# Graph network kernel: the sigmoid of alpha moved from the head into the batch loop, its row loaded by a transfer of its own

## What was changed

ScalarE's program begins with the square root alone, so only that function's table is loaded in the head. The sigmoid stands behind the first `agg_high` of the batch loop, once on the four columns of alpha and once on the whole row (128x512), which arrives by a new transfer of 256 KB, issued between x tile 3 and the adjacency. VectorE multiplies the row and makes the three sets of columns at the end of batch 1 (`step_columns`), behind the statistics of batch 0 and ahead of `split_f`. TensorE no longer spreads `c_n`, and ScalarE no longer copies it out of the bank. GpSimd's first `pt_scale` moves from batch 0 to batch 1, where there are now two. At the last batch ScalarE takes a root of one column again, which brings that table back ahead of the batch statistics.

```diff
...
@@ -318,6 +318,7 @@
             sp.dma_start(raw[:], weights).then_inc(weights_in, 16)
             for b in range(2, RING):
                 sp.dma_start(x_tile(b), x[b]).then_inc(x_arrived(b)[0], 16)
+            sp.dma_start(c_row[:], alpha_row).then_inc(c_row_in, 16)
             sp.dma_start(A_n[:], adj).then_inc(adj_in, 16)
             for b in range(RING, B):
                 if b == RING:
...
@@ -391,11 +392,10 @@
 
                     pool.wait_ge(agg_split, 1)
                 x_low(b + 2)
-                if b == 0:
+                if b == 1:
                     pool.wait_ge(Ah_ready, T)
                     pool.wait_ge(c_row_ready, 1)
                     pt_scale(0)
-                elif b == 1:
                     pt_scale(1)
                 elif b == 2:
                     pt_scale(2)
...
@@ -432,7 +432,6 @@
 
         @block.scalar
         def _(act):
-            act.activation(al, vec[:, AL:AL + T], ACT.Sigmoid).wait_op(vec_in, 16, GE).then_inc(al_ready, 1)
             act.activation(act_warm, eps, ACT.Sqrt).wait_op(consts_ready, 1, GE)
 
             def x_high(b):
...
@@ -460,8 +459,6 @@
             for t in range(T):
                 act.wait_ge(adj_t_in[t], 16)
                 act.activation(sum_junk[:, t], A_T[:, t], ACT.Copy, accum_out=cs[:, t:t + 1]).then_inc(colsum_ready, 1)
-                if t == 0:
-                    act.activation(c_row[:], bank[3], ACT.Copy).wait_op(c_row_mm, 1, GE).then_inc(c_row_ready, 1)
             act.activation(X_hi[:, 0], x_tile(0), ACT.Copy).wait_op(*x_arrived(0), GE).then_inc(X0_hi_ready, 1)
             act.activation(sd, deg, ACT.Sqrt).wait_op(deg_ready, 1, GE).then_inc(sd_ready, 1)
 
...
@@ -544,6 +541,12 @@
                     x_high(b + 2)
                 if b < B - 1:
                     agg_high(b)
+                if b == 0:
+                    act.activation(al, vec[:, AL:AL + T], ACT.Sigmoid).then_inc(al_ready, 1)
+                    act.activation(c_row[:], c_row[:], ACT.Sigmoid).wait_op(c_row_in, 16, GE).then_inc(al_row_ready, 1)
+                if b == B - 1:
+
+                    act.activation(act_warm, eps, ACT.Sqrt)
                 if b == 1:
                     center_weight()
                 if b >= 1:
...
@@ -691,11 +694,16 @@
             n = linked(dve.tensor_scalar(d_cl, vec[:, DV:DV + 1], 0.0, 1.0, ALU.max, ALU.min).wait_op(vec_in, 16, GE))
             constants_link = linked(dve.tensor_scalar(one_less_diag, vec[:, DG:DG + T], -1.0, 1.0, ALU.mult, ALU.add))
 
-            dve.tensor_scalar(c_n, al, DT * 0.5, None, ALU.mult).wait_op(al_ready, 1, GE).then_inc(c_ready, 1)
             dve.tensor_scalar(wTd[:], wT, d_cl, None, ALU.mult).wait_op(dve_link, n, GE).then_inc(wTd_ready, 1)
             dve.tensor_copy(R_hi[:, 0], ident[:]).wait_op(id_ready, 1, GE)
-            dve.tensor_scalar(c_d, al, -DT * 0.5, 1.0 - DT, ALU.mult, ALU.add).then_inc(c_d_ready, 1)
-            dve.tensor_scalar(c_dn, al, -DT, 1.0 - DT, ALU.mult, ALU.add).then_inc(c_d_ready, 1)
+
+            def step_columns():
+
+                dve.wait_ge(al_row_ready, 1)
+                dve.tensor_scalar(c_row[:], c_row[:], DT * 0.5, None, ALU.mult).then_inc(c_row_ready, 1)
+                dve.tensor_scalar(c_n, al, DT * 0.5, None, ALU.mult).wait_op(al_ready, 1, GE).then_inc(c_ready, 1)
+                dve.tensor_scalar(c_d, al, -DT * 0.5, 1.0 - DT, ALU.mult, ALU.add).then_inc(c_d_ready, 1)
+                dve.tensor_scalar(c_dn, al, -DT, 1.0 - DT, ALU.mult, ALU.add).then_inc(c_d_ready, 1)
 
             def r_powers(k):
 
...
@@ -785,6 +793,7 @@
                 if b >= 1:
                     z_stats(b - 1, 0)
                 if b == 1:
+                    step_columns()
                     split_f()
                 if b == 2:
                     r_powers(3)
...
@@ -1135,8 +1144,6 @@
             wake_clock(2)
             r_power(0)
             wake_clock(1)
-            pe.wait_ge(c_ready, 1)
-            spread(bank[3], c_n).then_inc(c_row_mm, 1)
             r_power(1)
             for t in range(T):
                 pe.wait_ge(adj_t_in[t], 16)
...
@@ -1155,8 +1162,6 @@
                     aggregate(b)
                 if b == 1:
                     pe.wait_ge(W1_ready, 1)
-
-                    pe.wait_ge(c_row_ready, 1)
                 if b == 2:
 
                     pe.wait_ge(dinv_row_ready, 1)
...
@@ -1371,9 +1376,10 @@
         "weights": np.ascontiguousarray(np.concatenate(
             [a["fc_in_w"], a["W1"].T, *a["W2"].T.reshape(-1, P, a["W2"].shape[0])], axis=1)),
     }
+    shared["alpha_row"] = np.ascontiguousarray(np.broadcast_to(a["alpha_train"], (P, nodes)))
     x_tiles = np.ascontiguousarray(x.reshape(batches, tiles, P, P).swapaxes(1, 2)).reshape(batches, P, tiles * P)
     maps = [{"x": np.ascontiguousarray(np.roll(x_tiles, -own * (c + 1), axis=0))} | shared for c in range(NCORES)]
-    order = ("x", "adj_t", "adj", "vectors", "weights")
+    order = ("x", "adj_t", "adj", "vectors", "weights", "alpha_row")
     nc = build_program([(n, list(maps[0][n].shape)) for n in order])
     results = run_bass_kernel_spmd(nc, maps, core_ids=list(range(NCORES))).results
 
```

More of the change, by code:

```diff
@@ L43, in g_slot, with gnn_core @@
     return (STEPS - 2 - j) // 2 if j % 2 == 0 else LEVELS + (STEPS - 1 - j) // 2
-def gnn_core(nc, x, adj_t, adj, vectors, weights, out):
+def gnn_core(nc, x, adj_t, adj, vectors, weights, alpha_row, out):
     B = x.shape[0]
@@ L189, in sem @@
             return ctx.enter_context(nc.semaphore(name))
-        vec_in, weights_in, adj_in = sem("vec_in"), sem("weights_in"), sem("adj_in")
+        vec_in, weights_in, adj_in, c_row_in = sem("vec_in"), sem("weights_in"), sem("adj_in"), sem("c_row_in")
         adj_t_in = [sem(f"adj_t_in{t}") for t in range(T)]
@@ L206, in gnn_core @@
             "Ah0_hi_ready", "Ah_hi_ready", "Ah_ready", "dinv_row_mm", "dinv_row_ready"))
-        al_ready, c_ready, c_row_mm, c_row_ready = (sem(n) for n in (
-            "al_ready", "c_ready", "c_row_mm", "c_row_ready"))
+        al_ready, al_row_ready, c_ready, c_row_ready = (sem(n) for n in (
+            "al_ready", "al_row_ready", "c_ready", "c_row_ready"))
         Pn_scaled, PT_scaled, c_d_ready, eye_scaled = (sem(n) for n in (
```

## What the kernel has to compute

```python
# x [16,512,128], adj [512,512]; stage one
A_norm = A + eye(n)
deg = A_norm.sum(0) + A_norm.sum(1) - diagonal(A_norm)
A_hat = A_norm * rsqrt(deg)[:, None] * rsqrt(deg)[None, :]
agg = einsum('nm,bmd->bnd', A_hat, x)
h = relu(batchnorm(agg @ W1.T + b1))
x = layernorm(x + batchnorm(h @ W2.T + b2))
# stage two, 8 Euler steps
h = x @ fc_in_w.T + fc_in_b
alph = sigmoid(alpha_train)[:, None]
w_eff = w * clip(d, 0, 1) @ w.T
for _ in range(8):
    f = alph * 0.5 * (adj @ h - h) + h @ w_eff - h + x
    h = h + f / 8
out = layernorm(x + h)
```

## Where the time went without the edit

| | before |
|---|---|
| time, median of 3 | 167.15 us (167.11 to 167.16) |
| the profiled execution's own time | 167.46 us |
| its span, slowest core (core 6) | 165.8 us |
| spans of the 8 cores | 164.7 to 165.8 us |
| busy: TensorE / VectorE / ScalarE / GpSimd | 156.7 / 113.1 / 106.9 / 64.2 us |
| share of the ending chain: TensorE / VectorE / ScalarE | 90% / 5% / 1% |

### Its profile

How to read it: one execution, slowest core, us unless ns; L and a number is a source line. 1 busy time by engine, 2 the same in 40 slices (tenths; PEclk the granted TensorE clock), 3 DMA queues, 4 the chain that set the end, 5 groups by cost and what they waited for, 6 DMA issues and landing times.

```text
span 165.8 us, 2465 instructions; the slowest of 8 cores (164.7 to 165.8 us)
## 1 busy us (share of the span) xinstructions
PE 156.7 (94%) x796; PEld 128.4 (77%) x796; DVE 113.1 (68%) x238; ACT 106.9 (64%) x228; POOL 64.2 (39%) x65
## 2 busy tenths in 40 slices
PE   3989999999999999999999999999999999999960
PEld 2868888888888888887766566688789899999950
DVE  2599789975959698788899999889861313301372
ACT  5769799899788888654599999625751213302061
POOL 6160796969999987945100000603300000000000
PEclk9999999999999999999999999999999999999997
DMA  3979832122223000000000000000000000000013
GB/s 36 285 164 277 237 117 63 65 63 63 68 82 110 0 2 0 0 4 0 0 0 0 0 0 4 0 2 0 0 0 4 0 0 0 4 0 0 0 36 95
DMA packets 4044, 7.38 MB, mean 44 GB/s; under 512 B 448, under 2 KB 1216, under 8 KB 3904
## 3 DMA queue, kind: packets, MB, share of 16 engines
q1 hardware_dynamic: 3888, 7.15, 15.5%
q10 hardware_dynamic: 144, 0.07, 0.1%
HBM read 6.69 MB, written 0.52 MB: 44 GB/s over the span
## 4 chain that ended last, share of the span: by engine, by line
PE 90%; DVE 5%; issue 1%; POOL 1%; ACT 1%; DVEq 0%; POOLq 0%
PE banks L1014 48%; PE banks L1080 8%; PE banks L1081 8%; PE banks L1084 8%; PE banks L1192 6%; PE banks L1046 3%; PE banks L1201 2%; PE banks L1238 1%; PE banks L1240 1%; PE banks L1244 1%; PE banks L1097 1%; DVE st_y L990 1%; PE banks L1041 1%; DVE small L717 1%; PE banks L1035 1%
## 5 line engine op out<-in xcount | busy, mean ns | idle before, releaser
L1080 PE MATMUL banks<-Ah_hi,X_hi 128*128 128x512 f32 x56 | 21.8, 390 | 0.0
L1081 PE MATMUL banks<-Ah_lo,X_hi 128*128 128x512 f32 x56 | 21.8, 390 | 0.0
L762 DVE TENSOR_TENSOR ag_lo<-ag,ag_hi 128x512 fp32r<-128x512 f32 x15 | 18.5, 1231 | 4.7 <-ACT ag_hi L490 3.7
L364 POOL TENSOR_TENSOR X_lo<-X_ring,X_hi 128x512 fp32r<-128x512 f32 x12 | 17.4, 1449 | 7.6 <-DVE ag_lo L762 6.2
L766 DVE BATCH_NORM_STATS2 st<-zT 128x6 f32<-128x512 f32 x28 | 19.0, 682 | 0.2 <-ACT zT L497 0.2
L497 ACT ACTIVATE zT<-banks 128x512 f32<-128x512 f32 x32 | 17.5, 594 | 2.5 <-DVE st L776 2.4
L581 ACT ACTIVATE zT<-zT,small 128x1024 f32<-128x1024 f32 (+1 forms) x18 | 18.5, 1086 | 0.4 <-DVE small L813 0.4
L758 DVE TENSOR_TENSOR ag<-banks,dinv_row 128x512 f32<-128x512 f32 x16 | 11.0, 688 | 7.8 <-PE banks L1084 7.3
L968 DVE TENSOR_TENSOR V_lo<-banks,V_hi 128x256 fp32r<-128x256 f32 x12 | 4.7, 423 | 15.6 <-ACT V_hi L655 15.6
L1084 PE MATMUL banks<-Ah_hi,X_lo 128*128 128x512 f32 x56 | 15.0, 389 | 0.0
L655 ACT ACTIVATE V_hi<-banks 128x256 fp32r<-128x256 f32 x12 | 4.4, 385 | 16.1 <-PE banks L1014 16.1
(11 more groups left out here) (216 smaller groups left out, 421.3 us busy)
## 6 DMA issues: line engine op xcount, KB each, us to landing
X_ring<-x SPq DMA_DIRECT2D x14, 256.0 KB, 2.9
A_T<-adj_t SPq DMA_DIRECT2D x4, 256.0 KB, 5.0
A_n<-adj SPq DMA_DIRECT2D x1, 1024.0 KB, 9.1
X_own<-x SPq DMA_DIRECT2D x2, 256.0 KB, 3.9
out<-y_out SPq DMA_DIRECT2D x3, 128.0 KB, 2.5
raw<-weights SPq DMA_DIRECT2D x1, 320.0 KB, 4.7
vec<-vectors SPq DMA_DIRECT2D x1, 73.5 KB, 2.0
out<-y_out ACTq DMA_DIRECT2D x1, 64.0 KB, 2.5
```

The costliest lines, as they stand in the source:

```text
L364: pool.tensor_tensor(X_lo[:, b % 2], x_tile(b), X_hi[:, b % 2].bitcast(F32), ALU.subtract).wait_op(X_hi_ready, b, GE).then_inc(X_split, 1)
L762: dve.tensor_tensor(ag_lo[:, b % 2], ag_32[:, b % 2], ag_hi[:, b % 2].bitcast(F32), ALU.subtract).wait_op(ag_hi_ready, b + 1, GE).then_inc ...
L1080: pe.matmul(bank[b % 2], X_hi[:, b % 2, k], Ah_hi[:, t], start=t == 0, stop=False)
L1081: pe.matmul(bank[b % 2], X_hi[:, b % 2, k], Ah_lo[:, t], start=False, stop=False)
```

## Measured

Slower: a run takes 1.3% more time than it did.

The kernel after the change takes 169.34 us against 167.13 us: a ratio of 1.0132, with a 95% interval of 1.0104 to 1.0159. Both times are medians over four executions, where one after the change, of 190.0 us, is left out, as it fell into a slower state with a lower granted clock on some cores (with it the median is 169.55 us). The kernel is 2.2 us slower, nearly three times what was forecast.

A forecast was written before the change was run, and what follows sets the result against it. Bound by the head's chain to dinv, then by TensorE without a break, 4.08 us a batch. Head -0.15 and loop +1.15 gave +1.0 us, taken as 0.8: 167.95 us, range 166.9 to 168.7.

The forecast's parts named there:

- Without the spread the head wins 0.15 us: Head: the next power, held 0.85 us by the spread, still needs R_lo; only about 0.15 us won, passing to dinv.
- this risk: Head: a longer cold clock, where the spread had kept TensorE busy, would cost more still; no size given.
- The loop's stalls: Batch loop: ScalarE 1.9 us late against room of 1.1 and 0.75 us, so TensorE stalls add 1.15 us.
- Where the stalls fall: Hidden groups of batches 2 and 3: TensorE stalls 0.8 us, then some 0.35 us more, waiting for low parts.
- The discount from 1.0 to 0.8 us: Whole sum: low parts could shrink by less GpSimd contention, so 0.8 us was taken for +1.0 us.
- The table load in the head was free, and so is the one at the last batch: ScalarE: the head's 1.28 us load stood in idle time; the second root load falls into about 2 us idle: nothing.

## Looking back

### Why the prediction was right in its direction and too small in its size

The main cause of the outcome is twofold. Of the 2.2 us, 1.16 us comes from stalls of TensorE in the batch loop, on all cores alike (61.78 us for 60.62 us from the first hidden product to the last batch): ScalarE and VectorE hand over the high and low parts late, because of the table load and the work on c. The rest comes from the head, where TensorE stays longer at the lower of its two clock levels once the spread of c is gone. The root of the degrees (`dinv`), without which no aggregation starts, comes 0.86 us later in the median of the cores and 1.4 us later at the latest core. With the spread alone taken out of the old kernel, it took 0.54% longer (0.27 to 0.81%). With work put into the gap in the new kernel and the columns of c made earlier, it was level with the old one (ratio 1.0018, 0.9994 to 1.0041).

- **"Without the spread the head wins 0.15 us": wrong, and the step that failed.** The forecast read that the first power of `w_eff` still has to wait for its low operand (`R_lo`) and booked the difference as a gain that passes through to dinv. The power did start sooner, 2.12 us behind the vectors for 2.40 us, but the gap ahead of it came in a stretch where TensorE was still at 1.2 GHz, and all eight cores then ran their second set of transposes in about 1.05 us for 0.60 to 0.68 us. From the first power to dinv it took 6.57 us for 5.58 us, and in the median of the cores dinv came 0.86 us later, where the forecast had it 0.15 us sooner. With only the spread gone from the old kernel that stretch took 6.59 us, and with four transposes in the gap of the new one 5.58 us. The forecast named this risk in one sentence behind the sum and gave it no number. The rows to price it were there: a wake product took 0.77 us at 4.23 us and 0.48 us at 7.99 us in the old kernel, and the spread stood between the two. The Trainium skill (TensorE: Matmul & The Clock Gate, "What's actually happening") says that the engine starts at 1.2 GHz and that the moment of its rise varies from run to run for the same kernel. The traces show the start and a like variation between the cores of one execution: after the change the rise comes on some cores right behind the second set of transposes, on others only once the fourth had begun, and on one behind it. The same section puts the ramp below 1% of a typical kernel's span. The 0.54% that the missing spread cost lies within that, and it is still six times the gain forecast for the head.
- **The loop's stalls, 1.15 us before a discount: right.** The forecast had the table load and the two sigmoids make ScalarE 1.1 us late, and the columns of c, made behind the statistics, make it 1.9 us late. `pn_scale`, ScalarE's scaling of the adjacency's rows by these columns, did wait 0.79 us for them. Measured: 1.16 us. With the columns made earlier 0.25 us was left, and with the table load taken out 0.34 us.
- **Where the stalls fall: partly wrong.** The forecast had 0.8 us at batch 2 and 0.35 us at batch 3. From one hidden group to the next it took 4.28 us for 4.08 us at batch 2 and 5.59 us for 4.64 us at batch 3, so 0.2 and 0.95 us. VectorE's low part of batch 2 took 0.73 us, not the 1.37 us of the old trace. In the old trace it began at 23.65 us, inside a GpSimd operation of 1.30 us; in the new one it began at 27.37 us and the GpSimd operation of 27.51 us took 1.75 us. That the two engines held each other up is read from this pair and was not tested. The sum did not change: lateness that does not stall TensorE at one batch stalls it at the next.
- **The discount from 1.0 to 0.8 us: a second miss, of 0.2 us.** It rested on shorter low parts. That of batch 2 was shorter, but that of batch 3, where most of the stall fell, took 1.37 us for 1.19 us.
- **"The table load in the head was free, and so is the one at the last batch": right.** With the gap filled, the new kernel took 5.58 us from the first power to dinv, as the old one with the load in its head. From the last batch to the end both kernels take 86.8 us. The Trainium skill (ScalarE: Activation LUTs, "What ACT_TABLE_LOAD costs") gives 1.283 us for a load, and about 1.38 us more for a drain. The load's rows show 1.28 us, and the sigmoid began 0.02 us behind it, so the trace agrees with the first figure, and this trace shows no second one.
- **The metric: not thought of.** The time is that of the last of eight cores, and after the change dinv came between 11.41 and 12.96 us, for 10.90 to 11.55 us before. On the last core half a microsecond of that came from vectors that landed at 3.91 us (3.12 us on this core before), and not from the clock. With the gap filled, seven cores ended by 166.5 us and one, whose vectors landed at 3.73 us, at 167.7 us. A change that widens the spread of the cores can cost more than its median says.

What stays open: whether it is the 0.36 us gap or the smaller amount of work that holds the clock level down, and why the vectors land at 2.9 us on one core and at 4.0 us on another. Nor does a filled gap settle it on every core: of 24 cores with it, 5 were still wholly or partly at the lower level in their second set of transposes. A gap is not the only condition either, since in the old kernel one core waited 0.47 us for its vectors and still had its full rate by 8.1 us. The 0.12 us between dinv and the first hidden product, which came with the missing spread alone too, is not explained.

### What to carry to other kernels

Before taking work from TensorE in the first microseconds, compare the lengths of equal products there and later: while they differ, taking work away can keep the clock low for longer, as it did here, and an idle slot may be worth filling. When work is moved onto an engine that feeds the busiest one, add up its lateness until it next goes idle and set that against the room ahead of each hand-over. Then look where the result is consumed: here four small operations placed behind a wait, where idle time stood ready 3.5 us earlier, made 0.91 us of a stall of 1.16 us.

### What the runs showed of the hardware

- Four 128x128 transposes in the gap helped to bring the clock up: in the three kernels that have them there, 19 of 24 cores took 0.60 to 0.75 us for the second set of adjacency transposes, and in the two kernels with nothing there all 16 took 1.05 us or more. Transposes run at both levels: four of them take 1.05 us at the lower one and 0.60 us at the upper one.
- The granted clock of the profile showed 1.00 from 2 to 9 us while a 128x512 product took 0.43 us in the chain for 0.23 us later.
- A load of a table and the two activations behind it took 1.93 us of ScalarE (18.78 to 20.71 us), and copies and identities that followed the sigmoid ran on without another load.
